# Cross-attention: sorting transfers issued by GpSimd, the next context asked for at head 5, and an inverse in two operations

## What was changed

The four sorting transfers of a batch (`move_sums`) are issued by GpSimd at the head of its turn of the loop, not by SyncE. The context for the batch three ahead is asked for by ScalarE at head 5 of a batch (once the values of the current batch are projected), not at the last value copy, at head 15 of the batch before. The inverse of the totals is two operations of 112 columns, behind heads 11 and 13, not one of 224 columns behind head 12; GpSimd waits for both.

```diff
--- before.py
+++ after.py
@@ -1345,6 +1345,7 @@
 
             KEYS_AT, ROTATE_AT, CAST_AT = (0, 1, 2, 4), (2, 3, 5, 6), (8, 12, 14)
             VALUES_AT, COPY_VALUES_AT = (8, 9, 10, 11, 12, 13), (11, 13, 15)
+            CONTEXT_AT, INVERT_AT = 5, (11, 13)
             TURNED_BY_ACT = (1, 3, 5, 7, 8, 9, 11, 13, 15)
             TURNED_BY_DVE = tuple(h for h in range(NHEAD) if h not in TURNED_BY_ACT)
 
@@ -1472,15 +1473,6 @@
                         after_wait(sp, g)
                         rows = (last - first) * HD
                         sp.dma_start(ks[at:at + rows, s], k_dram[s, DH * first:DH * last].rearrange("n (i h) t -> (n i) h t", h=NHEAD)).then_inc(ks_loaded[s], 16)
-
-                def move_sums(b, s):
-
-                    sp.wait_ge(o_copied, b + 1)
-                    wait(sp, o_scaled, b - 1)
-                    after_wait(sp, g)
-                    for e, to in enumerate((value_sum, power_sum)):
-                        for n in range(2):
-                            sp.dma_start(to[n * HALF:(n + 1) * HALF, s], o_sb[e::2, s, n::2]).then_inc(o_moved[s], 16)
 
                 load_context(sp, 2)
                 store_queries(FIRST)
@@ -1498,15 +1490,11 @@
                         sp.wait_ge(q_stored[0], 16 * (2 * BPC - 1))
                     if b == 10:
                         sp.wait_ge(q_stored[1], 16 * 2 * BPC)
-                    if b > 0:
-                        move_sums(b - 1, (b - 1) % 2)
                     load_queries(b + 2, b % 2)
                     store_parts(b + 2, b % 2)
                     load_keys(b + 2, b % 2)
                     if b < NCH - 1:
                         store_queries(OTHERS + 1 + b)
-                for b in range(B - 3, B):
-                    move_sums(b, b % 2)
 
             @block.gpsimd
             def _(pool):
@@ -1536,9 +1524,17 @@
                     pool.tensor_tensor(query(g_no, 0), turned_query(g_no, 0), turned_query(g_no, 2), ALU.subtract)
                     pool.tensor_tensor(query(g_no, 1), turned_query(g_no, 1), turned_query(g_no, 3), ALU.add).then_inc(q_whole, 1)
 
+                def move_sums(b, s):
+
+                    pool.wait_ge(o_copied, b + 1)
+                    wait(pool, o_scaled, b - 1)
+                    for e, to in enumerate((value_sum, power_sum)):
+                        for n in range(2):
+                            pool.dma_start(to[n * HALF:(n + 1) * HALF, s], o_sb[e::2, s, n::2]).then_inc(o_moved[s], 16)
+
                 def scale_sums(b, s):
 
-                    pool.wait_ge(inverted, b + 1)
+                    pool.wait_ge(inverted, DH * (b + 1))
                     pool.tensor_tensor(merged[:, :, chunk(b, L)], value_sum[:, s], power_sum[:, s], ALU.mult).then_inc(o_scaled, 1)
 
                 pool.memset(v[:], 1.0).then_inc(v_filled, 1)
@@ -1548,6 +1544,8 @@
                     lessen_keys(1, n)
                     lessen_queries(OTHERS, n)
                 for b in range(B - 2):
+                    if b > 0:
+                        move_sums(b - 1, (b - 1) % 2)
                     if b < NCH - 1:
                         turn_queries(OTHERS + 1 + b)
                     sum_keys(b + 2)
@@ -1558,6 +1556,7 @@
                     if b > 0:
                         scale_sums(b - 1, (b - 1) % 2)
                 for b in range(B - 3, B):
+                    move_sums(b, b % 2)
                     scale_sums(b, b % 2)
 
             @block.tensor
@@ -1708,18 +1707,19 @@
                     dve.wait_ge(t_ready, NHEAD * b + h + 1)
                     dve.tensor_copy(pt[:, h % PT_RING], turned_probs(h)).then_inc(pt_ready[0], 1)
 
-                def invert(b, s):
-
-                    dve.wait_ge(o_moved[s], 16 * 4 * (b // 2 + 1))
-                    dve.reciprocal(power_sum[:, s], power_sum[:, s]).then_inc(inverted, 1)
+                def invert(b, s, m):
+
+                    if m == 0:
+                        dve.wait_ge(o_moved[s], 16 * 4 * (b // 2 + 1))
+                    dve.reciprocal(power_sum[:, s, m], power_sum[:, s, m]).then_inc(inverted, 1)
 
                 def batch(b, s):
                     for h in range(NHEAD):
                         ahead(b, s, h + 4, bias_scores)
                         if (h + 1) % NHEAD in TURNED_BY_DVE:
                             ahead(b, s, h + 1, copy_probs)
-                        if h == 12 and precedes(b):
-                            invert(b - 1, 1 - s)
+                        if h in INVERT_AT and precedes(b):
+                            invert(b - 1, 1 - s, INVERT_AT.index(h))
                         if follows(b, 2) and h in ROTATE_AT:
                             rotate_keys(b + 2, ROTATE_AT.index(h))
 
@@ -1757,7 +1757,8 @@
                     bias_scores(0, 0, h)
                 copy_probs(0, 0, 0)
                 batches(dve, batch)
-                invert(B - 1, 1)
+                for m in range(DH):
+                    invert(B - 1, 1, m)
 
             @block.scalar
             def _(act):
@@ -1766,9 +1767,6 @@
 
                         wait(act, pv_done, QUADS * (b - 1))
                     act.wait_ge(v_ready, CK * b + c + 1)
-                    if c == CK - 1 and follows(b, 3):
-
-                        load_context(act, b + 3)
                     act.activation(v[:, s, c, :, 0::2], value_ps(c).rearrange("p (h d) -> p h d", d=HD), ACT.Copy).then_inc(v_read, 1)
 
                 def cast_keys(b, n):
@@ -1832,6 +1830,10 @@
                             ahead(b, s, h + 1, copy_probs)
                         if h == 1 and precedes(b):
                             copy_sums(b - 1, 1 - s)
+                        if h == CONTEXT_AT and follows(b, 3):
+
+                            act.wait_ge(v_ready, CK * (b + 1))
+                            load_context(act, b + 3)
                         if follows(b, 2) and h in CAST_AT:
                             cast_keys(b + 2, CAST_AT.index(h))
                         if follows(b) and h in COPY_VALUES_AT:
```

## The computation

```python
B, Lq, D = x.shape          # 16, 112, 256
Lk = context.shape[1]       # 375
H = NUM_HEADS               # 16
hd = D // H                 # 16
q = x @ Wq + bq
kv = context @ Wkv + bkv
k, v = jnp.split(kv, 2, axis=-1)
...
q = _larope(q, Lq)
k = _larope(k, Lk)
scores = jnp.einsum('bhqd,bhkd->bhqk', q, k) * SCALE
scores = jnp.where(context_mask[:, None, None, :], scores, -jnp.inf)
attn = jax.nn.softmax(scores, axis=-1)
out = jnp.einsum('bhqk,bhkd->bhqd', attn, v)
out = out.transpose(0, 2, 1, 3).reshape(B, Lq, H * hd)
return out @ Wo + bo
```

## The kernel as it stood

| | us |
|---|---|
| median of 3 runs (lowest, highest) | 1979.22 (1977.87, 1985.37) |
| profiled execution | 1980.65 |
| its span | 1978.8 |
| TensorE busy over the span | 1746.4 (88%) |
| attention batches | about 533 to 822 |
| TensorE busy from 533 to 822 | 269.4 |
| VectorE, ScalarE, GpSimd busy from 713 to 731 (one steady batch's length) | 13.67, 14.66, 5.40 |
| GpSimd busy from 569 to 587 (while it also turns queries) | 14.22 |
| VectorE, one inverse of the totals (16 of them) | 1.548 |

### Its profile

How to read it: one execution, slowest core, us unless ns; L and a number is a source line. 1 busy time by engine, 2 the same in 40 slices (tenths; PEclk the granted TensorE clock), 3 DMA queues, 4 the chain that set the end, 5 groups by cost and what they waited for, 6 DMA issues and landing times. The chain is left out here.

```text
span 1978.8 us, 33436 instructions
## 1 busy us (share of the span) xinstructions
PE 1746.4 (88%) x11006; PEld 1103.8 (56%) x11006; DVE 1421.8 (72%) x2635; ACT 1044.0 (53%) x1948; POOL 1005.9 (51%) x756
## 2 busy tenths in 40 slices
PE   7957887888889999789799999997899989998799
PEld 4433444444567777544444445444745746665699
DVE  6769999995477788568566766664754367886993
ACT  4776666672488888635566666564222231114342
POOL 1269889893372232006477777774000038664342
PEclk9979999999899999999899999998899989999899
DMA  2033433432588677340267655635630053335540
GB/s 73 0 125 113 138 134 121 139 130 67 119 185 191 172 173 182 83 138 1 83 222 234 202 186 169 214 97 167 219 100 1 17 170 121 137 126 180 196 136 17
DMA packets 147377, 261.12 MB, mean 132 GB/s; under 512 B 39877, under 2 KB 104038, under 8 KB 144534
## 3 DMA queue, kind: packets, MB, share of 16 engines
q1 hardware_dynamic: 129846, 216.22, 36.4%
q0 software_dynamic: 13824, 37.77, 6.0%
q10 hardware_dynamic: 3536, 4.99, 0.9%
HBM read 205.82 MB, written 49.44 MB: 129 GB/s over the span
## 5 line engine op out<-in xcount | busy, mean ns | idle before, releaser
L2335 POOL TENSOR_TENSOR soft_power<-soft_logit,soft_high 128x1024 f32<-128x1024 f32 x28 | 66.1, 2362 | 292.1 <-DVE soft_high L2409 291.8
L3191 PE MATMUL moe_up_ps<-moe_w_tile,ahead 128*64 128x352 f32 x1152 | 191.8, 477 | 1.3 <-issue 0.9
L3335 ACT ACTIVATE moe_w_tile<-moe_w 128x1216 f32 x144 | 175.1, 1217 | 24.9 <-issue 21.2
L3128 POOL DMA_INDIRECT moe_y<-ahead,moe_where x144 | 155.2, 1078 | 59.6 <-issue 40.2
L3122 POOL DMA_INDIRECT ahead<-moe_tok,moe_where x144 | 152.8, 1061 | 57.0 <-issue 41.1
L1786 ACT ACTIVATE xattn_prob<-xattn_sm,xattn_least 112x375 f32<-112x375 f32 x256 | 150.7, 603 | 28.0 <-DVE xattn_least L1703 27.6
L1023 POOL TENSOR_TENSOR mamba_x_state<-mamba_x_state,mamba_cx_all 128x896 f32<-128x896 f32 x64 | 133.6, 2087 | 26.6 <-DVE mamba_x_state L1081 26.6
L1017 POOL TENSOR_TENSOR xn<-mamba_u,mamba_b_all 128x896 f32<-128x896 f32 x64 | 133.5, 2088 | 14.6 <-DMA mamba_b_all<-mamba_b 14.6
L1703 DVE CUSTOM_DVE_ANT_0 xattn_sm<-xattn_s_ps,wide 112x375 f32<-112x375 f32 x256 | 130.1, 539 | 13.0 <-PE xattn_s_ps L1592 9.7
L1602 PE MATMUL xattn_pt_ps<-ident,xattn_prob 112*125 112x112 f32 x768 | 127.9, 276 | 5.6 <-ACT xattn_pt L1792 3.6
L1602 PEld LDWEIGHTS xattn_pt_ps<-ident,xattn_prob 112*125 112x125 f32 x768 | 115.2, 191 | 31.3 <-issue 13.9
(11 more groups left out here) (458 smaller groups left out, 4222.1 us busy)
## 6 DMA issues: line engine op xcount, KB each, us to landing
moe_w<-moe_w SPq DMA_DIRECT2D x64, 480.0 KB, 4.0
soft_w<-soft_w SPq DMA_DIRECT2D x16, 1024.0 KB, 6.6
mamba_b_all<-mamba_b SPq DMA_DIRECT2D x32, 448.0 KB
mamba_cx_all<-mamba_c SPq DMA_DIRECT2D x32, 448.0 KB, 3.6
mamba_cy_all<-mamba_c SPq DMA_DIRECT2D x32, 448.0 KB, 4.4
moe_w_tile<-moe_y SPq DMA_DIRECT2D x14, 1024.0 KB, 7.3
soft_logits<-soft_logit SPq DMA_DIRECT2D x28, 512.0 KB, 2.6
soft_logit<-soft_logits SPq DMA_DIRECT2D x14, 1024.0 KB, 5.0
```

What stands on the lines that cost most here:

```text
L3128: pool.indirect_dma_start(y_dram, bass.IndirectOffsetOnAxis(ap=where[:, 1, t:t + 1], axis=0), y_sb[:, 2 * s + i], None).then_inc(y_stored[ ...
L3191: mm = pe.matmul(up_ps[n * HALF:(n + 1) * HALF, i, 0:2 * I], xT[:, s % 2, at:at + HALF], w_tile[:, s, i, n, h * 2 * I:(h + 1) * 2 * I], st ...
L3335: place_weights = weight_placer(act, 0, lambda to, src: act.activation(to, src, ACT.Copy))
```

## On the chip

New time over old: 1.0103, so slower.

| | before | after |
|---|---|---|
| median of 10 runs (lowest, highest) | 1979.26 (1976.39, 1985.37) | 1999.01 (1991.90, 2007.35) |
| profiled execution | 1980.65 | 2005.89 |
| its span | 1978.8 | 2004.1 |

The ratio is 1.0103, with a 95% interval of 1.0083 to 1.0123: slower by 1%, little but clear of noise. The profiled execution of after lies 7 us above its median, so its trace holds a few us more than there are to explain.

A forecast was written before the change was run, and what follows sets the result against it. With TensorE busy 269.4 of 289 us in the attention batches, gains could come only from its waits of 7.5 and 6.6 us. The terms -2.5 - 1 + 2 + 2.2 gave +0.7 us, about 1980 us, range 1968 to 1996.

The forecast's parts named there:

- In batches 1 and 2 GpSimd also turns queries and is busy about 14 of 18 us; there I add 2 us together.: Attention batches 1 and 2: four sorting transfers added to GpSimd's work of turning queries cost 2 us together.
- A transfer costs GpSimd 1.06 us, by the row of the indirect ones.: GpSimd in steady batches: four transfers take 4.2 us and fit before the key sum with 1.6 us to spare.
- At the end, 2.2 us for later issue and first byte.: Behind the last batch: sorting transfers not hidden, 1.7 us longer to issue plus 0.5 us for a later first byte.
- The inverse in halves gives 2.5 us.: VectorE's queue held half as long at once: a third of TensorE's 7.5 us wait for biased scores saved, 2.5 us.
- The sorting transfers were never late on SyncE, where they leave behind the keys.: SyncE in the attention batches: sorting left at 729.2 us, behind the keys, when SyncE had nothing else to do.
- The context transfer at head 5 gives 1 us.: Attention batches: keys' stores and first loads get free engines, but 375 KB meets the last key loads; 1 us gained.
- The strongest other side: Attention batches: both TensorE waits vanish, 14 us less, with 2.2 us more at the end, 1967 us; faster given 0.15.
- The slower case in the same paragraph: GpSimd at 2 us a transfer: key sum 2 us late in 14 batches, half passed on, about 1996; slower given 0.20.

## Review

### Why the prediction was wrong

The prediction was 1980 us, no change, with a range of 1968 to 1996; the kernel took 1999.01 us, 1.03% slower (0.83% to 1.23%). The change moved the four transfers that sort a batch's sums from SyncE to GpSimd, asked for a later batch's context at another head, and split the inverse of the softmax totals into halves; both causes below come with the first of these.

**The main cause is the order of work in GpSimd's own program, in two batches.** GpSimd's transfers begin with a wait for ScalarE's copy of the last batch's sums, and they were put ahead of the turning of the queries, which needs nothing of that copy and had run before it. In batch 1 the turning began at 562.3 us, not 552.1 (the batch itself ran 3.1 us late), ScalarE waited 3.9 us for it, and batches 1 and 2 took 24.7 and 24.4 us, not 20.0 and 20.2: 9.0 us. About half of that is TensorE standing idle, 4.4 us more, and half is its lower granted clock in these batches, 0.86 and not 1.00, which made it 4.6 us longer busy with the same work. With the same transfers on GpSimd behind the turning of the queries, both batches took 20.2 us at a clock of 1.00, and the whole kernel was 0.42% slower than before (0.28% to 0.56%), not 1.03%. What the order costs the whole kernel is less certain than what it costs the two batches. Against a kernel on the same chip that kept the old order and had only its last four transfers on SyncE (0.77% slower than before) the new order is worth 0.35%. And in the traces the new order saves 8.7 us in batches 1 and 2, but the later batches of the stage take about 6 us longer, with longer waits for keys and for VectorE; why they do is open.

Step by step:

- *"In batches 1 and 2 GpSimd also turns queries and is busy about 14 of 18 us; there I add 2 us together."* This is the step that failed: it was 9.0 us. The sum looked at how busy GpSimd was and what four transfers cost, not at what they wait for. GpSimd's new work in batch 1 is 2.7 us; its new wait is 5.2 us, and it stands ahead of work that others need. The lower clock behind TensorE's idle time was not in the sum either.
- *A transfer costs GpSimd 1.06 us, by the row of the indirect ones.* A term sized too high: it costs 0.61 us. So the four fit into a steady batch even better than forecast: GpSimd still waits 3.4 us for the turned keys behind them. Batches 5 to 14 took 176.7 us with the change and 177.9 before.
- *At the end, 2.2 us for later issue and first byte.* It was nothing: from the last copy to the inverse 4.60 us, before 4.58. What did come there, 5.3 us of drain, was not in the sum at all: this is the second step that failed. The trace of before could have warned of it: at the end of the routed experts' block, where GpSimd issues 288 indirect transfers, its drain takes 10.06 us, 7.5 of them behind its last operation. In the blocks without a transfer from GpSimd its drains took up to 4.8 us but ended with its last operation. That the two long ones share a reason was not tested.
- *The inverse in halves gives 2.5 us.* TensorE's wait for biased scores did fall, from 7.5 to 3.0 us, but the halves are not shown to have done it: with the sorting alone on GpSimd and the inverse whole, it fell to 3.7 us. The halves alone, behind heads 11 and 13, cost 0.65% (0.45% to 0.84%): the first runs into totals still in transfer, and VectorE's wait for them was 16.2 us, 10.6 before. With the halves and the context but the sorting still on SyncE, the kernel was 0.54% slower (0.30% to 0.78%), with a wait of TensorE for VectorE of 19.4 us. Nor is the work of the halves the same as the whole's: two halves of 0.84 us, where the whole took 1.55.
- *The sorting transfers were never late on SyncE, where they leave behind the keys.* True only of their place behind the keys, and that place seems to have had a use, out of the keys' way. Moved alone to GpSimd they go out with the key loads, and TensorE's wait for keys grows from 6.6 to 20.3 us; that the one makes the other is argued, not tested by itself. The Trainium skill says in "DMA: Bandwidth & Descriptors", section "Issuing engines are not separate DMA queues", that transfers from SyncE, ScalarE and GpSimd run on the same 16 DMA engines and interleave. The trace agrees: with the sorting alone moved, the 375 KB key loads took a median of 6.8 us to land, 6.1 before. And on SyncE they were late at times: VectorE waited for them up to 2.7 us in a batch.
- *The context transfer at head 5 gives 1 us.* Alone it changes nothing that is clear (ratio 0.9987 to 1.0020), though the wait for keys falls to 3.1 us. Beside the sorting on GpSimd the wait for keys is 10.1 us with the whole change and 20.3 with the sorting alone; the two kernels differ in the inverse as well, so the context's share of that is not shown.
- *The strongest other side was given as the faster one, 1967 us.* The slower case in the same paragraph, 1996 us, had the right sign and another mechanism: dear transfers in every batch. They are cheap, and it was two batches and a barrier. (Its own terms, 2 us a transfer in 14 batches and at the end, give 1994 to 1998 us.)

The two causes make 14.3 us in the trace, and the other batches there give 0.6 us back. The medians differ by 19.75 us and the two traces by 25.3 us, so some 6 us of the one and 11.6 us of the other lie elsewhere and aren't settled in full. Part of it goes with the transfers on GpSimd, and it lies in TensorE's lower clock behind the barriers. The projection took 21.5 to 22.0 us in the four traces with such transfers and 20.4 to 21.1 in the four without; the granted clock over the 14 us around its start was 0.61 after and 0.76 before. The first 16 products of the router's block behind it took 7.77 to 7.89 us in the four and 6.20 us in the others, and over the first 3.5 us of them the clock was 0.51 to 0.55 in the four and 1.00 in the others. That makes 2 to 3 us. TensorE stood idle 2.39 us just ahead of these 16 products in all eight, so why the clock was low there only in the four is open. The routed experts varied between traces by 7 us (398.9 to 405.7 us from their first product of the up weights to their last product), the highest being that of the whole change; the traces with transfers on GpSimd and those without overlap there.

### What to carry to other kernels

An operation moved to another engine takes its wait with it, and engines work in order: ask first what stands behind it in the new program and whether that used to run before the awaited event; how busy the engine is doesn't say. Transfers from GpSimd left a bill here at the end of the block, 5.3 us for 64 of them, so compare the drains in the rows of the block's end. And a stage whose transfers keep an order in one queue (keys first, sorting behind them) loses that order when they go to two; parts of such a change should be timed together as well as alone.

### What the runs showed of the hardware

- GpSimd's drain at the end of the block: 0.762 us with no transfer issued from it in the block, 5.692 us with 60, 6.018 us with 64, although the last of the 60 was issued 14 us before the drain began. Above the 0.762 us that is 82 ns for each, an estimate from these two points. It does not carry over to indirect transfers: behind 288 of them the drain went on for 7.5 us after GpSimd's last operation, 26 ns for each.
- A plain transfer of 56 KB takes GpSimd 0.612 us to issue (median of 64), and SyncE 0.607 us: the same. The 144 indirect ones that fetch the experts' rows took GpSimd 1.06 us each on average.
- In the two batches in which TensorE stood idle for 4 us at a time, its granted clock was 0.86, and 1.00 in the same batches before. Right behind such a stand, from 570.4 to 575.0 us, it was 0.50, which is the lower of its two levels, 1.2 GHz of 2.4.
